# A shorter and earlier routing in an attention and mixture-of-experts block, with the second norm's late statistics on ScalarE and GpSimd

## The diff under test

Routing. The running base of the positions is one scan over the tiles' totals in place of eight dependent additions, counts are read from PSUM directly, and the records of a token's first and second choice are made together in one set of operations. The pieces of a sequence's routing are placed at new steps: gates and choices share a step for the first two sequences, and the counting matmuls stand behind the key product of their step, not between the two parts of the value product.

Loop. The attention state `kvb` is made ahead of the norm, statistics and routing pieces of its step. The early slot table is read three steps sooner (step 37 for 40), its rows are turned at steps 40 and 42 (43 and 44 before), and expert weights are loaded a little sooner. The scatters of the third and fourth sequence move behind the loop. After the loop ACT computes the first expert tile's first `h` ahead of the last normalisations. TensorE's warm-up uses a matrix of ones and starts before the constants are made.

Statistics. For the last ten tiles, 22 to 31, VectorE no longer runs bn_stats and bn_aggr on the residual: its addition also gives the row sum, POOL makes the mean from it, ACT the sum of squares about the mean, POOL the scale, and ACT normalises one step later than before.

```diff
...
         STEPS = NTILES + OUT
         TAIL = NTILES + KV + 1
         FRESH = TAIL - OUT
+        Z_MOVES = NTILES - NT
         GATES = 9
-        COUNTS, SCATTER = 3, 5
+        LOGITS, GATE_VALUES, CHOICES, COUNTS, POSITIONS, RECORDS = ((0, 0, 0), (1, 1, 1), (1, 1, 2), (2, 2, 3), (2, 2, 4),
+                                                                     (2, 2, 5))
+        SCATTERS = (3, 3, 4, 5)
+        LANDED = 6
         EARLY_BATCHES = 2
-        EARLY_TABLE = (EARLY_BATCHES - 1) * NT + ROUTE + SCATTER + 4
-        EARLY_TURN = {EARLY_TABLE + 3: (0, 1), EARLY_TABLE + 4: (2, 3)}
-        EARLY_LOADS = {NTILES + KV: 0, NTILES + KV + 3: 1, NTILES + KV + 6: 2}
-        EARLY_W1 = {EARLY_TABLE + 3: 0, EARLY_TABLE + 6: 1}
+        EARLY_TABLE = (EARLY_BATCHES - 1) * NT + ROUTE + LANDED
+        EARLY_TURN = {EARLY_TABLE + 3: (0, 1), EARLY_TABLE + 5: (2, 3)}
+        EARLY_LOADS = {NTILES + VK: 0, NTILES + VK + 3: 1, NTILES + VK + 6: 2, NTILES + VK + 9: 3}
+        EARLY_W1 = {EARLY_TABLE + 2: 0, EARLY_TABLE + 6: 1}
...
+                for lag, tiles in ((OUT + 1, range(0, FRESH)), (OUT + 2, range(FRESH, NTILES))):
+                    if t - lag in tiles:
+                        store_normed(t - lag)
+                if t == NTILES + VK:
                     sp.wait_ge(k_full, NTILES)
                 if t in EARLY_LOADS:
                     load_w1(0, EARLY_LOADS[t])
-                if t == STEPS - 4:
+                if t == EARLY_W2:
                     sp.wait_ge(num_full, NTILES - NT)
...
                 pool.sem_inc(recs_free, 1)
+
+            def norm_scale_2(v, part):
+
+                one = slice(v, v + 1)
+                pool.wait_ge(mv2_done, v + 1)
+                nc.gpsimd.tensor_scalar(ve2[:, one], mv2[:, v, 1:2], part, LN_EPS, ALU.mult, ALU.add).then_inc(ve2_done, 1)
+                pool.wait_ge(ve2_done, v + 1)
+                nc.gpsimd.tensor_tensor(rstd2[:, one], ve2[:, one], nhalf[:], ALU.pow).then_inc(rstd2_done, 1)
+                pool.wait_ge(rstd2_done, v + 1)
+                nc.gpsimd.tensor_scalar(shift2[:, one], mv2[:, v, 0:1], rstd2[:, one], -1.0, ALU.mult, ALU.mult) \
+                    .then_inc(shift2_done, 1)
+
+            def mean_2(v):
+
+                pool.wait_ge(x1_done, v + 1)
+                nc.gpsimd.tensor_scalar(mv2[:, v, 0:1], sum2[:, v:v + 1], 1.0 / D, None, ALU.mult).then_inc(mean2_done, 1)
 
             for t in range(STEPS):
...
-                v = tile_at(t, OUT)
-                if v is not None:
-                    one = slice(v, v + 1)
-                    norm_scale(v, mv2_done, mv2[:, v, 1:2], ve2[:, one], rstd2[:, one], ve2_done, rstd2_done)
-                    nc.gpsimd.tensor_scalar(shift2[:, one], mv2[:, v, 0:1], rstd2[:, one], -1.0, ALU.mult, ALU.mult) \
-                        .then_inc(shift2_done, 1)
+                if t - OUT in range(0, FRESH):
+                    norm_scale_2(t - OUT, 1.0)
+                if t - OUT - 1 in range(FRESH, NTILES):
+                    norm_scale_2(t - OUT - 1, 1.0 / D)
+                if t - OUT in range(FRESH, NTILES):
+                    mean_2(t - OUT)
                 for part in range(4):
-                    b = batch_at(t, ROUTE + SCATTER + part)
-                    if b is not None:
+                    b = batch_at(t, ROUTE + SCATTERS[part])
+                    if b is not None and b < EARLY_BATCHES:
                         if b == 0 and part == 0:
                             pool.wait_ge(tab_stored, 32)
-                        scatter(b, part // 2, NT // 2 * (part % 2))
+                        scatter(b, part)
                 v = tile_at(t, STATS)
...
+                b = batch_at(t, ROUTE + LANDED)
+                if b is not None and b < EARLY_BATCHES:
                     scatter_landed(b)
...
-            scatter_landed(B - 2)
-            for c in range(TOP_K):
-                for first in (0, NT // 2):
-                    scatter(B - 1, c, first)
-            scatter_landed(B - 1)
+            norm_scale_2(NTILES - 1, 1.0 / D)
+            for b in range(EARLY_BATCHES, B):
+                for part in range(4):
+                    scatter(b, part)
+                scatter_landed(b)
             for i in range(2):
...
                 nc.scalar.activation(x1n[:, v % 2, :], x1[:, v % 2, :], ACT.Identity, scale=rstd2[:, v:v + 1],
                                      bias=shift2[:, v:v + 1]).then_inc(x1n_done, 1)
 
+            def variance_x1(v):
+
...
                         act.wait_ge(o_full, v - 1)
                     split_hi(bank[7], at_hi[:, v % 2], att_hi_done)
-                v = tile_at(t, OUT + 1)
-                if v is not None:
-                    normalize_x1(v)
-                if t == TAIL + 2:
+                for lag, tiles in ((OUT + 1, range(0, FRESH)), (OUT + 2, range(FRESH, NTILES))):
+                    if t - lag in tiles:
+                        normalize_x1(t - lag)
+                if t - OUT - 1 in range(FRESH, NTILES):
+                    variance_x1(t - OUT - 1)
+                if t == EARLY_TABLE + 1:
...
-            normalize_x1(NTILES - 1)
             act.wait_ge(b1_landed, 16)
             b1_load(0, 0)
             relu(0, 0)
+            normalize_x1(NTILES - 2)
+            variance_x1(NTILES - 1)
+            normalize_x1(NTILES - 1)
...
                     dve.wait_ge(x1n_done, v - 1)
                     dve.wait_ge(x1_stored[v % 2], 16 * (v // 2))
                 dve.wait_ge(bo_added, v + 1)
-                ve_.tensor_tensor(x1[:, v % 2, :], pair_o[:, O0:O0 + D], xr[:, v % RRING, :], ALU.add).then_inc(x1_done, 1)
+                if v < FRESH:
+                    ve_.tensor_tensor(x1[:, v % 2, :], pair_o[:, O0:O0 + D], xr[:, v % RRING, :], ALU.add).then_inc(x1_done, 1)
+                else:
+                    ve_.scalar_tensor_tensor(out=x1[:, v % 2, :], in0=pair_o[:, O0:O0 + D], scalar=1.0,
+                                             in1=xr[:, v % RRING, :], op0=ALU.mult, op1=ALU.add,
...
             def route_positions(b):
 
                 step, k = stepper(b, 3)
-                step(ve_.tensor_copy(base[:, 0, :], base[:, NT, :]))
-                for t in range(NT):
-                    step(ve_.tensor_tensor(base[:, t + 1, :], base[:, t, :], cums[:, 1, E * t:E * (t + 1)], ALU.add))
-                step(ve_.tensor_tensor(pos[:], cums[:, 0, :].rearrange("p (t e) -> p t e", e=E), base[:, 0:NT, :],
-                                       ALU.add))
+                step(ve_.tensor_copy(totals[:, :, 0], base[:, :, NT]))
+                dve.wait_ge(cum_full, b + 1)
+                step(ve_.tensor_copy(totals[:, :, 1:NT + 1],
+                                     cum_bank(b)[:, R:2 * R].rearrange("p (t e) -> p e t", e=E)))
+                step(ve_.tensor_tensor_scan(base[:].rearrange("p e t -> p (e t)"), keep[:].rearrange("p e t -> p (e t)"),
+                                            totals[:].rearrange("p e t -> p (e t)"), 0.0, ALU.mult, ALU.add))
+                ve_.tensor_tensor(pos[:].rearrange("p t e -> p e t"),
+                                  cum_bank(b)[:, 0:R].rearrange("p (t e) -> p e t", e=E), base[:, :, 0:NT],
+                                  ALU.add).then_inc(cum_read, 1)
+                dve.wait_ge(cum_read, b + 1)
 
...
+                step(ve_.reciprocal(col(WS), col(WS)))
...
+            def route_records(b):
+
+                step, k = stepper(b, 4)
+                if b >= 2:
+                    dve.wait_ge(recs_free, b - 1)
+                both = lambda c: m[:, c:c + 2, :]
+                step(ve_.tensor_tensor(tmp[:], pos[:].unsqueeze(1).to_broadcast([P, 2, NT, E]), oh[:], ALU.mult))
+                step(ve_.tensor_reduce(both(SA), tmp[:], AX.X, ALU.add))
+                step(ve_.tensor_scalar(both(VA), both(SA), float(CAP), float(SLOTS), ALU.is_ge, ALU.mult))
+                step(ve_.tensor_tensor(both(SA), both(SA), both(VA), ALU.add))
+                step(ve_.scalar_tensor_tensor(out=slot_i[:, b % 2], in0=both(I1), scalar=float(STRIDE), in1=both(SA),
+                                              op0=ALU.mult, op1=ALU.add))
+                step(ve_.tensor_tensor(rec[:, b % 2, :, :, 1], both(G1),
+                                       col(WS).unsqueeze(1).to_broadcast([P, 2, NT]), ALU.mult))
+                ids = tok_id[:, b * NT:(b + 1) * NT].unsqueeze(1).to_broadcast([P, 2, NT])
+                ve_.tensor_copy(rec[:, b % 2, :, :, 0].bitcast(I32), ids).then_inc(rec_done, 1)
+                assert k[1] == PARTS[4], k[1]
...
-                    statistics_x1(v)
+                    else:
+                        statistics_x1(v)
...
                     attention(v)
+                b = batch_at(t, KVD - 1)
+                if b is not None:
+                    state(b)
...
+                for piece, steps in ((route_logits, LOGITS), (route_gates, GATE_VALUES), (route_choices, CHOICES),
```

(111 more changed lines are left out.)

22 lines of the change are left out of this document (2 added, 20 removed).

## What the kernel has to compute

```python
x = x + attention(layernorm(x))        # q, k, v, o: 512x512 with biases
#   qp, kp = elu(q) + 1, elu(k) + 1;  kv = sum_s kp v;  z = qp . sum_s kp
#   attn = qp kv / (z + 1e-6);  out = attn @ o_w.T + o_b
y = layernorm(x)
gates = softmax(y @ gating_w)          # 4096 tokens x 8 experts
topk_w, topk_idx = top_k(gates, 2)
norm_w = topk_w / (sum(topk_w) + 1e-8)
# position of an item = running count of its expert over all items before it;
# items at positions >= 1280 (the capacity) are dropped
h = relu(buf @ w1 + b1); out_e = h @ w2 + b2      # buf: 8 experts x 1280 x 512
x = x + sum over a token's kept items of norm_w * out_e[expert, position]
```

## Baseline

| | |
|---|---|
| time, median of 3 runs | 2086.13 us (2081.88 to 2088.33) |
| the profiled execution | 2083.56 us, span 2081.9 us |
| PE (TensorE matmul) busy | 1997.2 us, 96% |
| DVE (VectorE) busy | 925.4 us, 44% |
| ACT (ScalarE) busy | 622.1 us, 30% |
| POOL (GpSimd) busy | 438.3 us, 21% |
| chain that ended last | PE 89%, issue 3%, DVE 3%, ACT 2%, POOL 2%, DMA 1% |
| mean granted clock of TensorE | 0.985 of full speed |

### Its profile

The page is one execution under the profiler, slowest core; times in us unless marked ns, Lnnn a source line. Parts: engine busy times, 40 slices in busy tenths (PEclk is TensorE's granted clock), DMA queues, the critical chain, the costliest instruction groups (busy, mean ns, idle before and its releaser), DMA issues.

```text
span 2081.9 us, 29847 instructions
## 1 busy us (share of the span) xinstructions
PE 1997.2 (96%) x10552; PEld 1765.5 (85%) x10553; DVE 925.4 (44%) x1811; ACT 622.1 (30%) x961; POOL 438.3 (21%) x535
## 2 busy tenths in 40 slices
PE   8999999996999979999999999999999999999996
PEld 7899988986889969998998878889988988888895
DVE  5355566676732443346333432353244334334332
ACT  4433333332321331234122322232124123223221
POOL 1022224446521220221122021121120120220221
PEclk9999999998999989999999999999999999999998
DMA  7111222134420540244023321431143242232221
GB/s 188 65 51 62 81 78 67 56 104 145 127 41 21 152 97 0 40 111 116 20 40 91 101 55 26 126 84 23 30 111 98 38 111 91 45 101 92 55 41 20
DMA packets 115409, 156.15 MB, mean 75 GB/s; under 512 B 28560, under 2 KB 61456, under 8 KB 115344
## 3 DMA queue, kind: packets, MB, share of 16 engines
q1 hardware_dynamic: 93744, 112.13, 17.1%
q0 software_dynamic: 21600, 43.16, 11.3%
HBM read 113.16 MB, written 42.10 MB: 75 GB/s over the span
## 4 chain that ended last, share of the span: by engine, by line
PE 89%; issue 3%; DVE 3%; ACT 2%; POOL 2%; DMA 1%; SPq 0%; ACTq 0%; POOLq 0%; DVEq 0%
PE bank L1388 16%; PE bank L1389 16%; PE bank L1390 16%; PE pair_v L1388 7%; PE pair_v L1390 7%; PE pair_v L1389 7%; PE pair_o L1390 5%; PE pair_o L1389 4%; PE pair_o L1388 4%; PE bank L1396 1%; PE pair_v L1407 1%; PE bank L1512 1%; PE pair_o L1407 1%; POOL slot_table L569 1%; PE pair_o L1606 1%
## 5 line engine op out<-in xcount | busy, mean ns | idle before, releaser
L939 DVE CAST h_hi<-h 128x512 fp32r<-128x512 f32 x320 | 138.9, 434 | 859.7 <-ACT h L702 859.6
L555 POOL DMA_INDIRECT out_dram<-ys,tab_s x80 | 129.1, 1614 | 1035.7 <-ACT ys L689 1017.4
L1388 PE MATMUL bank<-w_hi,h_hi 128*128 128x512 f32 x752 | 296.3, 394 | 0.0
L1389 PE MATMUL bank<-w_lo,h_hi 128*128 128x512 f32 x752 | 295.0, 392 | 0.0
L1390 PE MATMUL bank<-w_hi,h_lo 128*128 128x512 f32 x752 | 294.9, 392 | 0.0
L702 ACT ACTIVATE h<-pair_v,b_cur 128x512 f32<-128x512 f32 x160 | 110.2, 689 | 510.1 <-PE pair_v L1390 510.1
L1388 PE MATMUL bank<-et_hi,w_hi 128*128 128x384 f32 (+1 forms) x640 | 230.5, 360 | 29.6 <-issue 17.8
L702 ACT ACTIVATE h<-bank,b_cur 128x512 f32<-128x512 f32 x160 | 109.9, 687 | 494.0 <-PE bank L1390 483.6
L1390 PE MATMUL bank<-et_hi,w_lo 128*128 128x384 f32 (+1 forms) x640 | 229.0, 358 | 0.0
L1389 PE MATMUL bank<-et_lo,w_hi 128*128 128x384 f32 (+1 forms) x640 | 228.6, 357 | 0.0
L1390 PE MATMUL pair_v<-et_hi,w_lo 128*128 128x384 f32 (+1 forms) x640 | 227.6, 356 | 0.0
(11 more groups left out here) (252 smaller groups left out, 3561.6 us busy)
## 6 DMA issues: line engine op xcount, KB each, us to landing
w_raw<-L_ffn_w_dram SPq DMA_DIRECT2D x128, 512.0 KB, 3.6
xb<-_attn_hidden_states_dram SPq DMA_DIRECT2D x32, 256.0 KB, 2.7
xr<-_attn_hidden_states_dram SPq DMA_DIRECT2D x32, 256.0 KB, 3.2
out_dram<-x SPq DMA_DIRECT2D x32, 256.0 KB, 3.5
normed<-x1n SPq DMA_DIRECT2D x32, 256.0 KB, 3.5
normed<-zrow SPq DMA_DIRECT2D x1, 2048.0 KB, 8.4
out_dram<-zrow SPq DMA_DIRECT2D x1, 2048.0 KB, 13.2
b_cur<-L_ffn_b_dram SPq DMA_DIRECT2D x8, 256.0 KB, 4.1
```

The lines of the kernel that those rows point to most:

```text
L555: nc.gpsimd.indirect_dma_start(out=out, out_offset=bass.IndirectOffsetOnAxis(ap=tab_s[:, h, 0:1].bitcast(I32), axis=0), in_=ys[:, h, :], i ...
L939: ve_.tensor_copy(h_hi[:, mm % 4, :], h32[:, mm % 2, :]).then_inc(h_split_hi, 1)
L1388: mm_(out_, lh, rh, start=(first and c == 0), stop=False, skip_group_check=shared)
L1389: mm_(out_, lh, rl, start=False, stop=False, skip_group_check=shared)
```

## Measured

Faster: a run takes 1.3% less time than it did.

The changed kernel takes 2059.9 us (median of 4 runs, 2055.95 to 2063.31) beside 2087.23 us for the kernel before on the same chip: ratio 0.9873, 95% interval 0.9847 to 0.9899, some 27 us. The two profiled executions differ by 22.2 us in span (2081.9 and 2059.7).

What follows compares the result with a forecast made beforehand. PE, busy 96% of the span, was taken as the bound, with only its holes before the first full expert tile able to close: 6 + 3 + 6 + 3 = 18 us, plus 4 of clock; 2086 less 22 is 2064 us, range 2050 to 2080.

Steps and rivals of the forecast that it cites:

- 18 us of holes: PE's waits before the first full expert tile: counts 6, early gather 3, attention state 6, first hidden block 3 us back.
- only the holes before the first full expert tile can close: Expert tiles, from about 520 us to the end, fill PE and are left alone, so only earlier PE holes can close.
- The counts: Third sequence: counting matmuls go behind the output product, VectorE drops statistics; PE's 6.3 us wait for `cnt` closes, 6 us.
- The attention state: VectorE makes `kvb` ahead of normalising, statistics and routing; of PE waits of 4.4 and 2.8 us, about 6 come back.
- The early gather: Table read three steps sooner and the turn as much sooner; half of PE's 6.3 us wait remains, 3 us back.
- The first hidden block: ACT computes the expert tile's first `h` before the last normalisation; of PE's 5.4 us wait, 3 us come back.
- VectorE was taken to be nearly their limit: VectorE, busy 7.4 to 8.0 of 10 us around the worst holes, is nearly the next limit, so no more gain taken.
- The way to a slower end: Last steps' POOL, ACT, POOL, ACT chain stalls PE 3 us in each of ten tiles: loss of 8, 2094 us; slower 0.06.
- The clock: PE's granted clock is 0.76, 0.66 and 0.68 around the worst holes; fewer holes should return another 4 us.

## Looking back

### Why the prediction was right, and where its sum was not

The main cause of the faster time is that PE waits less before the expert stage: from the first key addition to the fourth hidden block of the first expert tile the changed kernel takes 489.5 us where the kernel before takes 513.3, 23.8 us less. Of these, 18.5 us are less idle time of PE and 5.3 us less busy time for as many matmuls. The forecast had 18 us of holes and 4 us of clock for just this stretch, 22 us in all, and so 2064 us; measured were 2059.9 us, and 22.2 us between the profiled spans. The mechanism was right, but the agreement is partly luck. The waits that the forecast named lost 23.5 us and not 18, and new waits of 6.6 us stand in their place. Outside the stretch two things that the sum left out cancel: the start lost 9.2 us, and one wait deep in the expert stage shrank by 9 us.

- **That only the holes before the first full expert tile can close failed in one place.** The wait of PE at the first border between two experts fell from 14.4 to 5.4 us, deep inside the stretch that the change was said to leave alone. It hangs on where PE's code lies: with the old warm-up put back and 34 tiny matmuls ahead of the first tile, so that PE's program kept its length, the wait was 5.1 us; with the old warm-up alone it was 14.4 us, and the only difference is that padding. The time is in one branch of PE's program, over a body that isn't run there: its second run took 8.9 us before and 0.2 us after.
- **The warm-up was given no price.** Its 28 one-column matmuls on a full matrix of ones, with two wider ones, hold PE from 1.5 to 14.5 us, and the first key addition ends 9.2 us later. With the old warm-up put back it ended at 20.5 us for 28.9; the time stayed at 2061.2 us because the wait at the border grew by 9 us. With the padding as well, both gains are there: 2052.3 us.
- **The counts (forecast 6 us) were right in size.** PE's wait of 6.3 us for the third sequence's counts is gone. With their matmuls in front of their step again, the fourth hidden block came 6.3 us later; but a wait of only 3.1 us came back, and most of the delay was PE working at a lower clock (0.66 of full speed from 480 to 490 us, where the changed kernel has 1.00). The forecast let the 3.3 us of the first two sequences' counts stand; they went as well.
- **The attention state (forecast 6 us) was the right wait for the wrong reason.** All 7.2 us of waiting for it went, but made late again in the changed kernel it brought back only 2.3 us of waiting and 2.7 us of time. By elimination the shorter and moved routing on VectorE did the rest; no run puts it back, and how much of the other 10.6 us won in the loop is due to fewer operations and how much to their new steps was not taken apart.
- **The early gather (forecast 3 us) was wrong.** Its table is read three steps sooner, but PE's turn of the rows was moved up by three and two, so PE waits 5.1 us where it waited 6.3. With the table and the turns at their old steps the changed kernel was 2.7 us faster from the residual of tile 21 to the fourth hidden block, the first split of the expert weights having moved back too.
- **The first hidden block (forecast 3 us) was worth 0.8 us.** A wait of 5.4 us closes, but with the old order a wait of 3.0 us is all that comes back, and most of it is made up at once.
- **The statistics did not free the last steps.** VectorE was taken to be nearly their limit. With the statistics back on it the last steps and the first expert tile's blocks took 2.0 us longer, though the two operations take 0.69 and 0.18 us a tile for ten tiles. The way to a slower end, a chain over POOL and ACT, was there in one step: the third sequence's logits wait up to 7.8 us for the scale. It stayed cheap because it lies beside the wait for the gather. With the rows turned two and three steps later PE no longer waited for the gather, but the same chain made a hole of 8.4 us and nothing was won; with the gather issued behind the scale the hole fell to 2.4 us and the time to 2043.5 us.
- **The clock (forecast 4 us) came out near, at 5.3 us**, if all of the shorter busy time is put down to it; no run changes the clock alone. From the residual of tile 21 to the fourth hidden block its mean rose from 0.89 to 0.94 of full speed.

### What to carry to other kernels

Price every instruction that a change adds ahead of the first useful one, warm-up included, by its rows and not by its size on paper. When one wait is closed and the time stays, look which wait has taken its place: here it was the order of two pieces of work on GpSimd, an engine with time to spare, and turning it round won 10 us over the same kernel with the gather in front. In a program with loops, a change of the code's length can add or take 9 us at one branch; time an edit with the length kept, or look at the instruction packets, before crediting or blaming it.

### What the runs showed of the hardware that was not expected

- The first border between two experts costs PE 14.4 to 15.6 us or 5.1 to 5.4 us by where its code lies, with five or two 16 KB instruction packets around the hole. The first two runs of one branch over a body that isn't run there take 3.6 and 8.9 us in the one case (3.6 and 9.9 us in a second profile of the same kernel), and 3.3 to 3.6 and 0.2 us in the other. Later borders cost 2.4 us or less, and in the kernel before no packet passes on that queue between 762 and 1119 us, over five tiles and more of looped code.
- A matmul with one column of data is not cheap when its weights have 128 columns: 28 of them and two with 128 columns of data took 12.96 us, 0.43 us each, at the start of the run, and 34 with one column of weights took 1.84 us, 0.05 us each. The Trainium skill, "TensorE: Matmul & The Clock Gate", section "LDWEIGHTS (loading the stationary operand)", says that the time of a weight load goes with the number of its columns; these two rows agree in kind.
- GpSimd needs 1.3 to 1.5 us from one issue of an indirect transfer to the next (452.37, 453.86, 455.16, 456.47 us), and what stands behind four of them in its program waits for 5 us.
